# One-hot matrices of a top-3 routing stage: 96 small operations on one token tile each, or 12 large ones on sixteen

### What does this kernel compute?

```
an     = _rmsnorm(attn_out, gamma2)
shared = gelu(an @ sh_w1 + sh_b1) @ sh_w2 + sh_b2
aff    = softmax(an @ router_w + router_b)
topv, topi = top_k(aff, 3)
gates  = sum(one_hot(topi, 31) * topv[..., None], axis=-2)
h      = gelu(einsum('bsd,edh->besh', an, re_w1) + re_b1)
routed = einsum('bse,besh,ehd->bsd', gates, h, re_w2) + einsum('bse,ed->bsd', gates, re_b2)
out    = shared + routed + an + attn_out   (+ x)
```

### What does the change do?

`row_noh` and the ring of eight go. POOL, after its last `bias`, writes a table `numbers_t` of 128 x 16 elements per partition, 16-bit: each number 0 to 127 sixteen times, so that the token tile is the innermost index. DVE makes 16-bit copies of the rows, the tiles and the token numbers (`row_h`, `tile_h`, `token_h`). Then it takes the three choices k one by one with four operations for all sixteen token tiles: `hot_tile[k]` by comparing 78 x 16 elements, half of `hot_row[k]` (128 x 8), the product with the token numbers (78 x 16, in place), and the other half of `hot_row[k]`. The row or tile number being looked for is read again and again along the middle index. PE waits once per half, six times in all, and then does eight products; it reads `hot_row[k][:, :, i]` and `hot_tile[k][:, :, i]`, whose columns lie 16 elements (32 bytes) apart. The one-hots lie in memory that `mix` no longer needs by then (`c.ow`, `an`, `ao`), and DVE waits for the store of `an` that used it.

```diff
-        row_noh = a.sb("row_noh", [P, P], F16)
+        numbers_t = a.sb("numbers_t", [P, P, TILES], F16)
+        token_h, row_h, tile_h = (a.sb(n, [P, x, TILES], F16) for n, x in (("token_h", 1), ("row_h", TOPK), ("tile_h", TOPK)))
...
-        RING = 8
-        hot_row, hot_tile = a.sb("hot_row", [P, RING, P], F16), a.sb("hot_tile", [P, RING, NT], F16)
...
+        hot_row = [x.rearrange("p (n i) -> p n i", i=TILES) for x in (ow_h[:, 0:P * TILES], ow_h[:, P * TILES:2 * P * TILES], an_h)]
+        hot_tile = [ao_h[:, NT * TILES * k:NT * TILES * (k + 1)].rearrange("p (n i) -> p n i", i=TILES) for k in range(TOPK)]
...
             for n in range(STEPS):
-                pe.wait_ge(hot_done, n + 1)
-                pe.matmul(ids_b[:, 0:NT], hot_row[:, n % RING, :], hot_tile[:, n % RING, :], start=(n == 0),
-                          stop=(n == STEPS - 1)).then_inc(id_step, 1)
+                k, i = n // TILES, n % TILES
+                if i % HALF == 0:
+                    pe.wait_ge(hot_done, n // HALF + 1)
+                mm = pe.matmul(ids_b[:, 0:NT], hot_row[k][:, :, i], hot_tile[k][:, :, i], start=(n == 0), stop=(n == STEPS - 1))
+            mm.then_inc(id_step, 1)
...
+            pool.tensor_copy(numbers_t[:, :, :], row_no[:, :].rearrange("p (n o) -> p n o", o=1).to_broadcast([P, P, TILES]))\
+                .then_inc(spread, 1)
...
+            tick.add(dve.tensor_copy(tile_h[:, :, :], c.tile_no[:, :, :]))
...
-            for n in range(STEPS):
-                k, i = n // TILES, n % TILES
-                if n >= RING:
-                    dve.wait_ge(id_step, n - RING + 1)
-                dve.tensor_scalar(hot_row[:, n % RING, :], row_noh[:, :], c.row[:, k, i:i + 1], None, ALU.is_equal)
-                dve.tensor_scalar(hot_tile[:, n % RING, :], row_noh[:, 0:NT], c.tile_no[:, k, i:i + 1], t_nof[:, i:i + 1],
-                                  ALU.is_equal, ALU.mult).then_inc(hot_done, 1)
+            row_k = tick.add(dve.tensor_copy(row_h[:, :, :], c.row[:, :, :]))
+
+            dve.wait_ge(spread, 1)
+            dve.wait_ge(an_out[0], 16 * B // 2)
+            for k in range(TOPK):
+                is_tile = tick.add(dve.tensor_tensor(hot_tile[k], numbers_t[:, 0:NT, :], over_numbers(tile_h[:, k, :], NT), ALU.is_equal))
+                if k == 0:
+                    dve.wait_ge(tick_s, row_k)
+                half = slice(0, HALF)
+                dve.tensor_tensor(hot_row[k][:, :, half], numbers_t[:, :, half], over_numbers(row_h[:, k, half], P), ALU.is_equal)
+                dve.wait_ge(tick_s, is_tile)
+                dve.tensor_tensor(hot_tile[k], hot_tile[k], over_numbers(token_h[:, 0, :], NT), ALU.mult).then_inc(hot_done, 1)
+                half = slice(HALF, TILES)
+                dve.tensor_tensor(hot_row[k][:, :, half], numbers_t[:, :, half], over_numbers(row_h[:, k, half], P), ALU.is_equal)\
+                   .then_inc(hot_done, 1)
             dve.wait_ge(rowed, 1)
             dve.tensor_copy(c.experts[:, 0:NT], row_b[0:1, 0:NT]).then_inc(slots_known, 1)
-            dve.wait_ge(id_step, STEPS)
+            dve.wait_ge(id_step, 1)
```

More of the change, by code:

```diff
@@ L1398, in mix @@
             ("e_nof", [P, E]), ("j_nof", [P, TILES]), ("t_nof", [P, TILES]), ("p_nof", [P, 1])))
-        row_noh = a.sb("row_noh", [P, P], F16)
+        numbers_t = a.sb("numbers_t", [P, P, TILES], F16)
+        token_h, row_h, tile_h = (a.sb(n, [P, x, TILES], F16) for n, x in (("token_h", 1), ("row_h", TOPK), ("tile_h", TOPK)))
         pos, part = a.sb("pos", [P, TOPK, TILES]), a.sb("part", [P, TOPK, TILES])
-        RING = 8
-        hot_row, hot_tile = a.sb("hot_row", [P, RING, P], F16), a.sb("hot_tile", [P, RING, NT], F16)
+        ow_h = c.ow[:, :, :].rearrange("p k n -> p (k n)").bitcast(F16)
+        an_h = an[:, 0, :, :].rearrange("p s d -> p (s d)").bitcast(F16)
+        ao_h = ao[:, :, :, :].rearrange("p h s d -> p (h s d)").bitcast(F16)
+        hot_row = [x.rearrange("p (n i) -> p n i", i=TILES) for x in (ow_h[:, 0:P * TILES], ow_h[:, P * TILES:2 * P * TILES], an_h)]
+        hot_tile = [ao_h[:, NT * TILES * k:NT * TILES * (k + 1)].rearrange("p (n i) -> p n i", i=TILES) for k in range(TOPK)]
         of_tile, cmp, one_root = a.sb("of_tile", [P, 1]), a.sb("cmp", [P, E]), a.sb("one_root", [P, 1])
         rank_b, count_b, ct_b, row_b, ids_b = op[0], op[1], tp[1], tp[0], op[1]
-        STEPS = TOPK * TILES
+        STEPS, HALF = TOPK * TILES, TILES // 2
         set_up, numbers, chosen, member_done, spread_in, exped = (a.sem(n) for n in (
@@ L1409, in mix @@
             "counted", "nt_ready", "totals", "placed", "tile_of", "rowed", "hot_done", "id_step", "slots_known"))
-        small_in, factors_in, last_scaled = (a.sem(n) for n in ("small_in", "factors_in", "last_scaled"))
+        small_in, factors_in, last_scaled, spread = (a.sem(n) for n in ("small_in", "factors_in", "last_scaled", "spread"))
         x1_in = [a.sem(f"x1_in{i}") for i in range(B)]
@@ L1434, in over_tiles, with over_numbers @@
             return x.rearrange("p (o e) -> p o e", o=1).to_broadcast([x.shape[0], n, E])
+        def over_numbers(x, n):
+            return x.rearrange("p (o i) -> p o i", o=1).to_broadcast([P, n, x.shape[1]])
         def over_experts(x, n=TILES):
@@ L1763, in _ @@
                     dve.wait_ge(set_up, SETS)
-                    for dst, source in ((e_nof, e_no), (j_nof, j_no), (t_nof, t_no), (row_noh, row_no), (p_nof, p_no)):
-                        dve.tensor_copy(dst[:, :], source[:, :]).then_inc(numbers, 1)
+                    for dst, source in ((e_nof, e_no), (j_nof, j_no), (t_nof, t_no), (token_h, t_no), (p_nof, p_no)):
+                        dve.tensor_copy(dst[:, 0, :] if dst is token_h else dst[:, :], source[:, :]).then_inc(numbers, 1)
                     dve.wait_ge(numbers, 5)
```

### What did one profiled run look like?

How to read it: one execution, slowest core, us unless ns; L and a number is a source line. 1 busy time by engine, 2 the same in 40 slices (tenths; PEclk the granted TensorE clock), 3 DMA queues, 4 the chain that set the end, 5 groups by cost and what they waited for, 6 DMA issues and landing times. The chain is left out here.

```text
span 1055.9 us, 19030 instructions
## 1 busy us (share of the span) xinstructions
PE 934.4 (88%) x5522; PEld 690.8 (65%) x5522; DVE 672.3 (64%) x2043; ACT 547.1 (52%) x1371; POOL 478.1 (45%) x613
## 2 busy tenths in 40 slices
PE   7979998997989899669999999998997769999973
PEld 4655555654757576457776776766885359999951
DVE  5865675672796888567777776651554845333366
ACT  5647886783342434357777777661233125555520
POOL 6013573543887878711123332242410056444675
PEclk9989999997999999979999999998998779999975
DMA  7658657433668758889777778727796035446854
GB/s 236 213 168 235 195 179 179 148 107 120 239 227 297 260 207 305 296 218 251 185 200 194 201 204 218 188 72 195 244 299 197 1 96 158 134 135 127 156 169 129
DMA packets 148022, 200.21 MB, mean 190 GB/s; under 512 B 21370, under 2 KB 89753, under 8 KB 147922
## 3 DMA queue, kind: packets, MB, share of 16 engines
q1 hardware_dynamic: 136162, 175.36, 54.8%
q0 software_dynamic: 6048, 16.52, 7.2%
q10 hardware_dynamic: 5712, 7.13, 2.2%
HBM read 121.37 MB, written 77.46 MB: 188 GB/s over the span
## 5 line engine op out<-in xcount | busy, mean ns | idle before, releaser
L990 DVE CUSTOM_DVE_ANT_0 a_sm<-a_sc,keep_mask_qk 128x512 f32<-128x512 f32 (+3 forms) x256 | 118.2, 482 | 65.0 <-PE a_sc L906 58.2
L721 DVE CUSTOM_DVE_ANT_0 rope_x<-a_sc,keep_mask_qk 128x512 bf16<-128x512 f32 (+3 forms) x256 | 112.0, 487 | 56.8 <-PE a_sc L616 50.2
L978 ACT ACTIVATE a_probs<-a_sm,a_neg 128x512 f32<-128x512 f32 (+3 forms) x256 | 140.1, 552 | 8.4 <-DVE a_neg L990 8.4
L1853 POOL DMA_INDIRECT ex_y<-an,keep_ids x78 | 75.6, 969 | 133.9 <-POOLq L61 75.1
L905 PE MATMUL a_sc<-a_ka,a_qa 128*128 128x512 f32 (+3 forms) x256 | 96.9, 379 | 26.4 <-POOL a_ka L887 20.0
L887 POOL CAST a_ka<-a_ka 64x512 fp32r<-64x512 f32 x64 | 38.9, 608 | 177.6 <-DMA a_qa<-qs 176.9
L1281 POOL TENSOR_TENSOR rope_rot<-rope_wqkv 128x512 f32<-128x512 f32 x64 | 94.3, 1489 | 33.1 <-DVE rope_wqkv L1346 33.0
L911 PE MATMUL a_tp<-keep_ident,a_probs 128*128 128x128 f32 x640 | 105.3, 281 | 0.0
L911 PEld LDWEIGHTS a_tp<-keep_ident,a_probs 128*128 128x128 f32 x640 | 75.2, 142 | 25.6 <-issue 17.4
L1987 DVE COPY ex_w<-keep_w 128x514 f32 x78 | 33.7, 432 | 90.5 <-ACT ex_hid L1937 87.9
L1231 PE MATMUL p_ub<-rope_km,rope_wh 128*128 128x512 f32 x256 | 82.0, 402 | 6.0 <-DVE rope_km L1336 6.0
(11 more groups left out here) (269 smaller groups left out, 2106.2 us busy)
## 6 DMA issues: line engine op xcount, KB each, us to landing
a_qa<-qs SPq DMA_DIRECT2D x128, 128.0 KB, 4.1
ks<-rope_rot SPq DMA_DIRECT2D x40, 256.0 KB, 3.1
qs<-rope_rot SPq DMA_DIRECT2D x40, 256.0 KB, 2.1
ye<-ex_ysb SPq DMA_DIRECT2D x78, 128.0 KB
rope_qm<-qs SPq DMA_DIRECT2D x64, 128.0 KB
rope_km<-ks SPq DMA_DIRECT2D x64, 128.0 KB
qs<-rope_qm SPq DMA_DIRECT2D x32, 256.0 KB, 2.6
vs<-rope_vout SPq DMA_DIRECT2D x16, 512.0 KB, 3.3
```

The source lines that it names most:

```text
L721: return dve.tensor_tensor_reduce(out=junk[:, JUNK[qb]:JUNK[qb] + n], in0=src, in1=c.mask_qk[:, S - n:S], scale=1.0, scalar=-3e38, op0=ALU ...
L978: act.activation(probs[:, h % PR, rows(qb)], sm[:, h % SM, rows(qb)], ACT.Exp, bias=neg[:, h % 2, qb:qb + 1], scale=-1.0, accum_out=sums[: ...
L990: return dve.tensor_tensor_reduce(out=sm[:, h % SM, rows(qb)], in0=src[:, 0:n], in1=c.mask_qk[:, S - n:S], scale=-1.0, scalar=3e38, op0=AL ...
```

### What were the times without the change?

| | us |
|---|---|
| median of three runs | 1054.77 |
| lowest and highest | 1049.03, 1056.14 |
| the profiled execution's own time | 1058.01 |
| its span, first to last instruction | 1055.9 |
| PE busy in it | 934.4 (88%) |
| DVE busy in it | 672.3 (64%) |
| mean granted clock of TensorE | 0.933 |

### Faster or slower?

Faster: a run takes 0.71% less time than it did.

| | before | after |
|---|---|---|
| median of 20 runs each, us | 1053.74 | 1046.42 |
| ratio of the times, 95% interval | | 0.9929 [0.9912, 0.9946] |
| the profiled execution's own time, its span, us | 1058.01, 1055.9 | 1046.54, 1044.8 |
| start of `tile_no` to the copy of the ids, us | 18.83 | 10.75 |
| copy of the ids to the end of the last `yb`, us | 163.70 | 164.34 |

The change takes 7.5 us off (5.7 to 9.3 by the interval), 0.7%. The forecast was 1046.0, and a change of less than 1%. (`yb` is the bank of an expert's second matrix product, L1912 before.)

The account below looks back on a forecast made before the run. DVE's one-hots at the end of `mix` were taken as the bound; DVE and PE times put the ids copy at 840.0 for 848.70, so 1054.77 - 8.7 = 1046.1, given as 1046.0; range 1043 to 1049, 8 in 10 1041.5 to 1054.0.

Parts of the forecast that it names:

- DVE is the bound, and a microsecond there is one of the end: End of `mix`: DVE busy 15.69 of 15.86 us; a microsecond saved before 848.70 should be one of the end.
- 0.53 ns per element: New 16-bit two-input DVE operations: 0.72 and 0.60 us start to start, 7.87 us for three choices.
- The f32 rival: 16-bit comparison with a repeated input runs at 1.05 ns per element on DVE: 1.9 us saved, 1052.9; chance 0.09.
- 114 ns per step of PE: PE's products of the one-hots: the 128-column load sets the pace at half clock, eight take 0.91 us.
- PE behind DVE by one group: PE has the fifth group done at 838.9, after the last half is ready at 838.5; the sixth starts then.
- the 164 from which PE sets the pace: Step of PE, in ns, above which PE and not DVE sets the pace: 2.63 us / 16.
- The rival of strided reads: PE reads columns 32 bytes apart at half the rate, 228 ns a step: 5.0 us saved, 1049.8; chance 0.18.
- No overlap, 346 ns: Each PE product on strided operands costs its load and its own time: slower, 1055.4; chance 0.05.
- The clock stays at 0.50: PE stays at the 1.2 GHz level for all of it; rival of full clock 11.7 us saved, 1043.0, chance 0.10.
- POOL's table and the store of `an` cost nothing: Table at most 7.7 us from 775.85, wanted at 830.5; the wait for the store is over long before.
- The total: Whole kernel: median 1054.77 less 8.7 us is 1046.1, given as 1046.0; chance of the forecast 0.56.

Follow-up runs that it names:

- f32_numbers: Changed kernel with only the 48 row, 48 tile and 16 token numbers kept in f32; ratio to before 0.9971, stage 17.32 us.
- tile_outermost: Changed kernel, all 16-bit, with the tile index outermost and the repeated number innermost, PE's columns side by side; ratio to before 0.9963, stage 16.56 us.
- pairs: Changed kernel with only two token tiles innermost, PE's columns 4 bytes apart in place of 32; ratio to before 0.9878, again 0.9914; stage 9.46 us.
- side_by_side: Changed kernel with PE reading flat stretches of the same memory, token numbers not the routing's and cut at 2047; not timed, stage 9.46 us.
- after_third: The changed kernel run once more, without an edit; ratio to before 0.9927, stage 10.76 us.

### Why was the prediction right, point by point?

- **DVE is the bound, and a microsecond there is one of the end.** Held in the main. Of the 8.08 us in the stage 0.64 go between the ids and the last `yb`. From there to the end of the span the changed kernel takes 44.1 us and before took 43.5; the ten other profiles have 44.0 to 44.3, and why is not known. From `tile_no` to the end 6.8 us are left (226.0 - 219.2); the timing says 7.5, 5.7 to 9.3.
- **0.53 ns per element.** Held: 0.52 measured; durations 0.80 and 0.69 us for 0.81 and 0.69. From `tile_no` the last operation on the tokens ended after 8.07 us (833.68), forecast 8.03 (837.9 - 829.87). The f32 rival asked for 1.46 and 1.23 us, which f32_numbers and tile_outermost show. It lost because all operands are 16-bit and the index order keeps different numbers next to each other; neither alone is enough.
- **114 ns per step of PE.** This is the term that was mis-sized: 150 ns. It accounts for the whole miss of the stage: from the last operation on the tokens to the ids were forecast 840.0 - 838.0 = 2.0 us and measured 836.36 - 833.74 = 2.62, and 16 steps of 0.036 us are 0.58. Two errors lay in 114. First, columns side by side take 63 ns: the load of 128 columns, which the prediction let set the pace, does not; 63 ns fit the 78 columns of the product (69 at the 0.89 ns each of the earlier trace rows). The Trainium skill, "TensorE: Matmul & The Clock Gate", section on the back-to-back issue gap, gives the spacing of products alone, without their loads, as the width divided by 1.2 at the half clock, an estimate of 65 ns for 78 columns. The 63 ns agree, though here each product has a load. Second, the 32 bytes, which the sum put at nothing, add 87 ns. That 51 ns too much and 87 too little left a miss of only 36 is luck.
- **PE behind DVE by one group.** Held by little: 150 ns is just under the 164 from which PE sets the pace, so PE was 98% busy and kept up.
- **The rival of strided reads** was right in kind and not in size: the distance between columns costs a factor of 2.4, but from 63 ns and not from 114, so 150 came out and not 228. The rule of the Trainium skill, "SBUF — State Buffer", section on the DMA port swizzle, that full speed takes at least two hits per 16-byte line, agrees in kind: one hit at 32 bytes, 150 ns; four at 4 bytes or eight side by side, 63. Which of the two operands is the slower one was not tried.
- **No overlap, 346 ns:** ruled out by 150.
- **The clock stays at 0.50.** Held in the stage. After it the clock came back 1.5 us later than before, where the prediction had thought only of a gain; that goes with the 0.64 us given back. How much it is changes from execution to execution (0.28 us in the third profile of the changed kernel).
- **POOL's table and the store of `an` cost nothing.** Held: 1.89 us (forecast at most 7.7), and no wait at the first one-hot.
- **The total.** That 1046.0 came within 0.4 us of 1046.42 is luck in part: the sum took off 8.7 us, 1.2 more than was measured, from 1054.77, the median of three runs, and that of twenty is 1053.74.

### What carries over to other kernels?

A 16-bit operation with two inputs ran at 0.52 ns per element here, and lost that rate with one f32 input or with a value repeated along the innermost index. A run of two different neighbours was enough, so a repeated value belongs on a middle index. The engine that reads the result pays for the layout: before a transposed layout is chosen for DVE, look at the distance that it leaves between PE's columns, and keep it at 4 bytes rather than 32. Time a stage from an event ahead of it, since runs of one kernel can differ by more than the stage gains.

### What did the runs show of the hardware that was not expected?

- A product with a 128-column load and 78 moving columns, 16-bit, takes 150 ns a step when columns lie 32 bytes apart, at a granted clock of 0.50 and of 1.00 alike (148); side by side or 4 bytes apart 63 ns at 0.50, and 4 bytes apart 40 ns at 1.00.
- The time at the half clock behind the stage is not fixed, not even for one kernel, and the experts' time follows it. The clock came back to 1.00 between 12.0 and 12.9 us after the ids in three profiles of the changed kernel, and after 10.2 and 11.5 us in two of pairs. From the ids to the last `yb` took 162.55 us where the clock came back after 9.7 us (side_by_side, whose gathers fetch other rows), 163.03 after 10.2 (pairs), 163.70 after 11.4 (before), 163.98 after 12.0 (after_third) and 164.34 after 12.9 (after).
- 4.04 us of dummy products brought the clock back 5.2 us after the ids and took 2.7 us off that time in one kernel; in another, where the clock fell again behind them, they took nothing off.
